# Local attention: statistics of the first norm by running sums on ScalarE, GpSimd's small operations for two tiles at once

**Profiler page.** How to read it: one execution, slowest core, us unless ns; L and a number is a source line. 1 busy time by engine, 2 the same in 40 slices (tenths; PEclk the granted TensorE clock), 3 DMA queues, 4 the chain that set the end, 5 groups by cost and what they waited for, 6 DMA issues and landing times.

```text
span 1491.7 us, 30430 instructions
## 1 busy us (share of the span) xinstructions
PE 1357.5 (91%) x10047; PEld 1238.4 (83%) x10047; DVE 1188.1 (80%) x2607; ACT 912.7 (61%) x2475; POOL 495.4 (33%) x616
## 2 busy tenths in 40 slices
PE   7789998864999999999459999999999999999997
PEld 5466666643789888888359999999999999999997
DVE  0399999994677888888667888888888888888885
ACT  2333444332566666665347787777877777877775
POOL 1267788865000031053512212222222222222222
PEclk9899999987899999999579999999999999999998
DMA  3523666554342132132367786776877777777772
GB/s 118 121 95 129 226 224 232 210 179 114 130 167 60 47 100 76 50 121 86 112 225 226 218 253 206 208 228 211 249 222 206 223 226 223 240 207 210 233 225 60
DMA packets 150267, 257.12 MB, mean 172 GB/s; under 512 B 24786, under 2 KB 106336, under 8 KB 150112
## 3 DMA queue, kind: packets, MB, share of 16 engines
q1 hardware_dynamic: 135664, 235.83, 47.7%
q0 software_dynamic: 14448, 19.35, 7.7%
HBM read 175.18 MB, written 79.95 MB: 171 GB/s over the span
## 4 chain that ended last, share of the span: by engine, by line
PE 68%; DVE 19%; ACT 3%; issue 2%; DMA 1%; POOL 1%; SPq 0%; POOLq 0%; DVEq 0%; ACTq 0%
PE bank L1059 32%; PE bank L1087 15%; DVE mem L1669 5%; DVE mem L1644 3%; DVE sc L1648 3%; PE bank L824 3%; PE bank L846 3%; PE bank L834 2%; DVE mem L1674 2%; PE bank L920 2%; PE bank L803 2%; PE bank L1051 1%; PE bank L787 1%; PE bank L808 1%; PE bank L871 1%
## 5 line engine op out<-in xcount | busy, mean ns | idle before, releaser
L1059 PE MATMUL bank<-xmh,w12h 128*128 128x256 f32 (+1 forms) x1344 | 378.9, 282 | 1.4 <-DVE xml L2077 1.4
L1059 PE MATMUL bank<-xmh,w12l 128*128 128x256 f32 (+1 forms) x1344 | 379.1, 282 | 0.0
L1059 PE MATMUL bank<-xml,w12h 128*128 128x256 f32 (+1 forms) x1344 | 379.0, 282 | 0.0
L1582 POOL DMA_INDIRECT out_rows<-mem,idm x77 | 122.8, 1595 | 433.4 <-ACT mem L1433 399.0
L1059 PEld LDWEIGHTS bank<-xmh,w12h 128*128 128x128 f32 x1344 | 258.7, 192 | 1.8 <-DVE xml L2077 1.8
L1059 PEld LDWEIGHTS bank<-xml,w12h 128*128 128x128 f32 x1344 | 258.7, 192 | 0.0
L1059 PEld LDWEIGHTS bank<-xmh,w12l 128*128 128x128 f32 x1344 | 258.6, 192 | 0.0
L1400 ACT ACTIVATE mem<-bank,mem 128x256 f32<-128x256 f32 (+1 forms) x336 | 153.3, 456 | 161.1 <-issue 107.0
L2101 DVE SCALAR_TENSOR_TENSOR mem<-bank,mem 128x256 f32<-128x256 f32 (+1 forms) x336 | 154.4, 459 | 107.8 <-ACT mem L1400 107.7
L2077 DVE TENSOR_TENSOR w12l<-w,w12h 128x512 fp32r<-128x512 f32 x336 | 218.4, 692 | 9.3 <-ACT w12h L1420 9.2
L1420 ACT CAST w12h<-w 128x512 fp32r<-128x512 f32 x336 | 191.9, 623 | 14.5 <-DMA w<-in_w 14.4
(11 more groups left out here) (236 smaller groups left out, 2853.0 us busy)
## 6 DMA issues: line engine op xcount, KB each, us to landing
w<-in_w SPq DMA_DIRECT2D x84, 1024.0 KB, 6.9
w3s<-in_w SPq DMA_DIRECT2D x42, 1024.0 KB, 6.2
xs_d<-zero SPq DMA_DIRECT2D x44, 903.0 KB, 6.8
mem<-xs_d SPq DMA_DIRECT2D x35, 258.0 KB, 2.8
hu_d<-mem SPq DMA_DIRECT2D x35, 256.0 KB, 3.2
mem<-hu_d SPq DMA_DIRECT2D x64, 128.0 KB
mem<-in_xp SPq DMA_DIRECT2D x19, 384.0 KB
mem<-in_b SPq DMA_DIRECT2D x42, 128.0 KB, 6.4
```

Source lines behind the costliest of these rows:

```text
L1059: last = pe.matmul(ps, w[c], x[c], start=(q == 0), stop=(q == len(parts) - 1))
L1582: nc.gpsimd.indirect_dma_start(out=out_f[:, :], out_offset=bass.IndirectOffsetOnAxis(ap=idm[s][m][:], axis=0), in_=ym[s][:, m], in_offset= ...
```

**Starting point.**

| | us |
|---|---|
| median of three runs | 1491.15 |
| profiled execution, its own time | 1493.47 |
| its span in the trace | 1491.7 |
| 120 to 320 us: busy VectorE of 200 us | 193.86 |
| 120 to 320 us: busy TensorE | 174.41 |
| 120 to 320 us: busy GpSimd | 161.94 |
| 120 to 320 us: busy ScalarE | 84.16 |
| in a later stage: one Square of 128x256 with a running sum (L1297) | 0.407 |
| the reading of its sum, a separate record | 0.190 |

**Task.**

```python
h = tok(x)                                   # 64 images, 36 patches + class token, 256 wide
h = concat([h, txt], axis=1)                 # 32 text tokens: 69 rows per image
h = h + local_attn(layernorm(h))             # windows of 4 rows, stride 2, 16 heads of 16
h = h + ffn(layernorm(h))                    # attention and a mixture of 8 experts, 2 per row

def layernorm(x, eps=1e-5):
    m = mean(x, axis=-1); v = var(x, axis=-1)
    return (x - m) / sqrt(v + eps)
```

**Modification.** The first seven turns of the first norm (`HEAD`) stay as they were. For the other tiles VectorE's bn_stats and bn_aggr go. ScalarE instead passes over a tile twice: `a_sums` (Identity, with the sum of the row as a second output) at the end of its turn, and `a_squares` (Square with the negative mean as bias, again with the sum) early in the next turn, behind `l_turned` and ahead of `qkv_out`. GpSimd makes the two means of a pair in one instruction at the end of its turn, behind the `l_scale` pair, and scale and bias of a pair in three instructions at the start of the next turn; before it was three instructions per tile.

```diff
+HEAD = 7
+def pair_of(a):
+    return (a - HEAD) // 2
...
             def a_norm(a):
...
-                act.activation(xn[s][:], hh if i is None else h_sb[:, i, :], ACT.Identity,
-                               bias=r1[s][:, 2:3], scale=r1[s][:, 1:2]).then_inc(a_xn, 1)
+                if a < HEAD:
+                    bias, scale = r1[s][:, 2:3], r1[s][:, 1:2]
+                else:
+                    r, q = r2[pair_of(a) % 2], (a - HEAD) % 2
+                    bias, scale = r[:, 5, q:q + 1], r[:, 4, q:q + 1]
+                act.activation(xn[s][:], hh if i is None else h_sb[:, i, :], ACT.Identity, bias=bias, scale=scale)\
+                   .then_inc(a_xn, 1)
+
+            def a_sums(*tiles):
+                for q, i in enumerate(tiles):
+                    n = turn_of(i) - HEAD
+                    act.wait_ge(a_h0, embeds_before(i))
+                    if i >= 3:
+                        act.wait_ge(a_txt, 16)
+                    if i >= 8:
+                        act.wait_ge(a_text, 32)
+                    need(act, a_sum, n)
+                    act.activation(junk[0][:], h_sb[:, i, :], ACT.Identity, accum_out=r2[n // 2 % 2][:, 0, q:q + 1])\
+                       .then_inc(a_sum, 1)
+
+            def a_squares(*tiles):
+                for q, i in enumerate(tiles):
+                    n = turn_of(i) - HEAD
+                    r = r2[n // 2 % 2]
+                    act.wait_ge(a_mean, n // 2 + 1)
+                    need(act, a_sqr, n)
+                    act.activation(junk[1][:], h_sb[:, i, :], ACT.Square, bias=r[:, 1, q:q + 1],
+                                   accum_out=r[:, 2, q:q + 1]).then_inc(a_sqr, 1)
...
             a_norm(6)
+            a_sums(*new_tiles(0, 6))
             for j in range(WT + 4):
...
                     l_turned(j - 2)
+                a_squares(*new_tiles(j, 6))
...
                     h1_out(j - 2)
+                a_sums(*new_tiles(j, 8))
...
+            def a_means(k):
+                r = r2[k % 2]
+                pool.wait_ge(a_sum, 2 * k + 2)
+                nc.gpsimd.tensor_scalar(r[:, 1, :], r[:, 0, :], -1.0 / D, None, ALU.mult).then_inc(a_mean, 1)
+
+            def a_scales(k):
+                r = r2[k % 2]
+                cp.tile(k)
+                pool.wait_ge(a_sqr, 2 * k + 2)
+                cp(nc.gpsimd.tensor_scalar(r[:, 3, :], r[:, 2, :], 1.0 / D, 1e-5, ALU.mult, ALU.add))
+                cp(nc.gpsimd.tensor_tensor(r[:, 4, :], r[:, 3, :], half[:], ALU.pow))
+                nc.gpsimd.tensor_tensor(r[:, 5, :], r[:, 4, :], r[:, 1, :], ALU.mult).then_inc(a_rs, 2)
+            a_means(0)
...
-                for i in new_tiles(j, 6):
-                    a_scale(turn_of(i))
+                if new_tiles(j, 6):
+                    a_scales(j)
                 if j < WT:
                     w_weights(j)
...
                     l_scale(2 * (j - 3) + 1)
+                if new_tiles(j, 8):
+                    a_means(j + 1)
...
                 if j < WT:
                     w_scores(j)
-                for i in new_tiles(j, 6):
-                    a_stats(turn_of(i))
```

More of the change, by code:

```diff
@@ L319, in program @@
         r1 = [sb(f"r1_{s}", [128, 4]) for s in range(2)]
+        r2 = [sb(f"r2_{s}", [128, 6, 2]) for s in range(2)]
+        junk = [sb(f"junk{s}", [128, D]) for s in range(2)]
+        a_sum, a_mean, a_sqr, a_pc = sem("a_sum"), sem("a_mean"), sem("a_sqr"), sem("a_pc")
         xn = [sb(f"xn{s}", [128, D]) for s in range(2)]
@@ L1483, in a_scale @@
                   .then_inc(a_rs, 1)
-            for a in range(7):
+            for a in range(HEAD):
                 a_scale(a)
+            cp = Chain(pool, a_pc, 2)
+            def a_means(k):
[10 more added lines that the diff above has]
+            a_means(0)
             cl = Chain(pool, l_cp, 2)
```

**Outcome.** The kernel now needs 0.54% less time.

The changed kernel takes 1484.29 us (median of five runs, 1483.46 to 1485.20) against 1492.69 us for the kernel before in the same comparison (five runs): a ratio of 0.9946, 95% interval 0.9935 to 0.9957, so 8.4 us less. Its profiled execution took 1483.46 us and shows a span of 1481.6 us.

What follows compares the result with a forecast made beforehand. VectorE was taken to bound the local-attention loop; of 15.7 us removed, 3.5 us in ten turns plus 3.3 us in turns 0 to 3, less 1 to 2 us at the start, gave 5.2 us less: 1486 us, range 1478 to 1493.

Steps and rivals of the forecast that it cites:

- The pace: Local-attention loop: VectorE, busy for 97%, sets 16.87 us a turn; the change takes 1.12 us out of each of 14.
- What is given back: Ten turns: ScalarE's squares wait for GpSimd's late means and delay the exponential; about 0.35 us a turn stays, 3.5 us.
- The terms of the chain: Path to ScalarE's exponential: means 0.3, squares 1.2, copies 0.8, exponential 0.42 us, ending at about 219.1 us.
- The wait of VectorE's row sums for the exponential: Loop turn on VectorE: row sums, ready at 218.25 us, wait almost 0.9 us and keep 0.25 us of the gain.
- The first turns: Turns 0 to 3, little second norm ahead of the means: keep 3.3 of 4.5 us; start gives 1 to 2 back.
- the net sum: Turns 0 to 3 with the start: 3.3 us kept, less 1 to 2 us given back ahead of ScalarE's copies.
- GpSimd's batching: First norm's scale and bias on GpSimd: four instructions per pair, not six; no gain of its own in the sum.

**Why the prediction was right, and where its sum was short.**

The prediction said 1486 us, in a range of 1478 to 1493; the change took the kernel from 1492.69 to 1484.29 us. That the two times lie only 1.7 us apart is in part luck: 5.2 us less was forecast, from 1491.15 us, and 8.4 us less was measured, of which 5.1 us lie in the local-attention loop, the part that the prediction added up. The main cause of the gain is that VectorE, which set the pace of the local-attention loop, is relieved of 1.12 us of bn_stats and bn_aggr in each of the 14 turns that have new tiles; about a third of it arrives, as in ten of these turns VectorE then waits for ScalarE's exponential. With these instructions put back as extra work, and everything else of the change in place, the kernel took 1493.47 us against 1493.73 us for the kernel before: the gain was gone.

**The pace.** VectorE was said to bound the loop at 16.87 us a turn. Right: without any statistics for the first norm a turn takes 15.75 us, 1.12 us less, which is just the time from the first bn_stats of the first norm to the first of the second.

**What is given back.** Of these 1.12 us, the prediction said, most would be lost in the ten turns that have new tiles and full second-norm work: GpSimd makes the means only behind its second-norm chains, ScalarE's squares wait for them, and the copies and the exponential stand behind the squares. Right. Those ten turns became 3.69 us shorter (168.15 to 164.46 us) where 3.5 us was forecast, out of 11.2 us that the removed instructions took. VectorE's waits for the exponential in them are 0.3 to 1.1 us long, 6.2 us in all. With nothing changed but the place of the means, ahead of the second-norm chains, the ten turns took 157.90 us and the kernel 1478.34 us, 15.4 us less than the 1493.73 us of the kernel before, 11.2 us of it in the loop. So it was the order on GpSimd that cost the 6.6 us (164.46 less 157.90), and not ScalarE's passes, which were all still there: without any statistics the ten turns took 157.15 us, only 0.75 us less.

**The terms of the chain.** The means were put at 0.3 us and took 0.24 us, the squares at 1.2 us and took 1.20 us, the copies at 0.8 us and took 0.73 us. The wait of VectorE's row sums for the exponential was put at almost 0.9 us. In the same turn of the loop (turn 9) they started 2.13 us behind VectorE's subtraction, and 1.42 us with the means made earlier, so the wait cost 0.71 us.

**The first turns.** Turns 0 to 3 were to keep 3.3 us, less 1 to 2 us given back at the start. From turn 0 to turn 4 the loop is 1.37 us shorter (66.00 to 64.63 us), near the net sum, but it is not spread as the prediction had it: turn 3, the last before the means come late, brings 1.10 us, and turns 0 to 2 only 0.27 us together. In turns 0 and 1 VectorE waits for the exponential in both kernels, in turn 0 for 4.1 us before and 5.0 us after, so its own work is not what counts there.

**GpSimd's batching.** It was given no gain of its own, and has none: alone it gives 1492.25 us, a ratio of 0.9992 (0.9982 to 1.0002).

**What the sum left out.** All in all the loop became 5.07 us shorter, where 5.2 us was forecast, yet the medians differ by 8.4 us. The rest lies outside the loop, for which the prediction had no term. In the two profiled executions 1.7 us of it comes ahead of turn 0, before any changed instruction has run (VectorE's first product of the loop starts at 59.55 and 57.81 us, the first new sum on ScalarE at 63.16 us), and 3.3 us behind turn 16 (profiled spans differ by 10.1 us in all, more than the medians). Ahead of turn 0, 1.2 us is there at the first copy out of PSUM (13.04 and 11.81 us), of which 0.2 us at the first matmul (6.95 and 6.71 us). Behind turn 16, 0.8 us is one gather on TensorE, 5.50 us before and 4.66 us after; over the 5.6 us from its start the granted clock was 0.50 before, the lower of its two levels (1.2 GHz) throughout, and 0.68 after, where it rose to the upper one within the gather. In both TensorE had been idle for over 6 us ahead of it, waiting for VectorE.

From the start of turn 16 to the end the six kernels (before, changed and the four variants of the experiments) took 1156.0 to 1160.5 us, in no order of their loops. But the changed kernel and the one with the means made earlier are the two shortest, with 1156.0 and 1156.1 us, and the other four took 1158.3 to 1160.5 us. The medians point the same way: less the change of the loop, these two lie 3.3 and 4.2 us below the kernel before, and the three others (batching alone, statistics put back, no statistics) 0.8 to 1.7 us. So some of the 3 us behind the loop may belong to the change; no run shows by what way, and this stays open.

**What to carry to other kernels.**

Work that leaves the engine that sets the pace is worth its own time only while everything that the engine then needs is ready that much earlier; here the exponential had ended 1.65 us ahead of the row sums (217.72 and 219.37 us), more than the 1.12 us taken away, but the change's own new work put its end 1.2 us later in the turn (2.10 us behind VectorE's subtraction, 0.88 us before), and two thirds of the gain of a turn went into a new wait. When an engine's statistics are handed to another, look at where each small link of the new chain stands in the program order of its engine: one instruction of 0.24 us behind 5 us of other work cost 6.6 us in ten turns, and moving it gave them back. Batching the small operations of GpSimd, which was not on the path, brought nothing by itself (1492.25 against 1493.73 us, a difference that its interval does not tell from none).

**What the runs showed of the hardware.**

Where a small operation of GpSimd met VectorE's product of two SBUF tensors in these traces, it lasted until that product ended. With 128x1 inputs, the same addition (L1552) took 2.15 us at 205.86 us, to 208.01 us, and 0.23 us four instructions later; VectorE's products of two SBUF tensors (L1702, two in a row) had begun at 204.31 us and ended at 207.93 us. VectorE's reduction behind them (L1706) does not have this effect: the 0.23 us fell into it. Made earlier, the 0.24 us operation for the means meets the same products:

```profile
204.43 2.28 POOL L1532 TENSOR_SCALAR r<-r 128x2 f32<-128x2 f32 x1
206.79 0.22 POOL L1552 TENSOR_SCALAR lr<-lmv 128x1 f32<-128x1 f32 x1
```

It costs GpSimd little there, since the second-norm operation behind it (L1552), which took 2.15 us in the changed kernel, takes 0.22 us instead. The Trainium skill, "SBUF — State Buffer" (section "SBUF: two separate sides"), says that VectorE and GpSimd share a pair of ports as an exclusive lock, taken for a whole instruction when VectorE reads two SBUF inputs and GpSimd reads SBUF. These two traces agree: the held operation ends about 0.1 us behind VectorE's product.

A pass of ScalarE with a running sum is two records, and its length depends on its operands: over 128x256 the sum with constant scale and bias took 0.42 us, the square with a bias read from SBUF 0.51 us (a square with constants, in a later stage of the kernel before, 0.41 us), the norm with bias and scale from SBUF 0.60 us, and reading a sum 0.19 us each time. The Trainium skill, "ScalarE: Activation LUTs" (section "What ACT_TABLE_LOAD costs"), gives about 93 ns for each such operand; the steps of 0.09 us here agree.
